# A shorter opening of maxima in a fused attention and mixture-of-experts layer: two heads in place of three

## What was changed

Two heads (24 pieces) are done before chunk 0. Chunks 0 to 5 hold six pieces each, and from chunk 6 on each holds four as before; from there the number of pieces done at each chunk is the same in both versions. A table says in which chunk each head's maxima are turned: heads 0 to 2 before the opening's second half, in chunk 0 and in chunk 2, head 3 in chunk 4, head 4 in chunk 6. The piece that takes the bank of the turned maxima waits for ScalarE's copy. ScalarE's copy of head 1's row, which stood ahead of all exponentials, now stands behind the first one.

```diff
-        LEAD = 9
-        GROUPS = 3 * NH
+        FIRST = 2 * NP_
         LAST = NC_ * NP2
+        STARTS = [FIRST + min(6 * c, 4 * c + 12) for c in range(LAST + 3)]
+        TURNS = [[i for i in range(1, NH) if NP_ * (i + 1) <= STARTS[c] and (c == 0 or NP_ * (i + 1) > STARTS[c - 1])]
+                 for c in range(LAST + 2)]
+
+        TURNED_IN = {0: NP_ + 2}
+        for c in range(LAST + 2):
+            for i in TURNS[c]:
+                TURNED_IN[i] = STARTS[c] + (2 if STARTS[c] % NP_ == 0 else 1)
+        ROW_OF = {number: i for i, number in TURNED_IN.items()}
...
             row(0)
-            row(1)
             for c in range(LAST):
-                m, k, grp = c // NC_, c % NC_, LEAD + c
+                m, k = c // NC_, c % NC_
                 exp(c, 0, 0)
-                if grp % 3 == 0 and grp <= GROUPS:
-                    row(grp // 3 - 1)
+                for i in TURNS[c]:
+                    row(i)
                 exp(c, 0, 1)
...
-                if n == 2 and i > 0:
-                    pe.wait_ge(row_done, i)
-                elif NP_ * i + n > 2:
-                    pe.wait_ge(s_taken, NP_ * i + n - 2)
+                if number in ROW_OF:
+                    pe.wait_ge(row_done, ROW_OF[number] + 1)
+                elif number > 2:
+                    pe.wait_ge(s_taken, number - 2)
...
-            for grp in range(LEAD):
-                if grp % 3 == 0 and grp > 0:
-                    turn(grp // 3 - 1)
-                for j in range(4):
-                    piece(grp, j)
+            for n in range(FIRST):
+                if n == NP_:
+                    turn(0)
+                piece(n)
             for c in range(LAST + 2):
-                grp = LEAD + c
-                ahead, turning = grp < GROUPS, grp % 3 == 0 and grp <= GROUPS
                 if c >= 2:
                     values(c - 2, 0)
                     values(c - 2, 1)
-                if turning:
-                    turn(grp // 3 - 1)
+                for i in TURNS[c]:
+                    turn(i)
                 banks = [(part, x) for part in range(len(PARTS[c % NC_])) for x in range(2)] if c < LAST else []
-                for j in range(4):
+                ahead = list(range(min(STARTS[c], NP_ * NH), min(STARTS[c + 1], NP_ * NH)))
+                for j in range(max(4, len(ahead))):
                     if j < len(banks):
                         scores_T(c, *banks[j])
-                    if ahead:
-                        piece(grp, j)
+                    if j < len(ahead):
+                        piece(ahead[j])
```

More of the change, by code:

```diff
@@ L392, in row @@
                     act.wait_ge(row_in[i % 4], 16 * (i // 4))
-                act.activation(neg_row[i % 4][:, :], ps_s[2][0:KB, 0:P], ACT.Copy, scale=-1.0).then_inc(row_done, 1)
+                act.activation(neg_row[i % 4][:, :], ps_s[TURNED_IN[i] % 3][0:KB, 0:P], ACT.Copy, scale=-1.0).then_inc(row_done, 1)
             def exp(c, part, x):
@@ L450, in _, with piece @@
         def _(pe):
-            def piece(grp, j):
-                i, n = grp // 3, 4 * (grp % 3) + j
+            def piece(number):
+                i, n = number // NP_, number % NP_
                 t, k0, w, diag = PIECES[ORDER[i % 2][n]]
@@ L468, in turn @@
             def turn(i):
+                at = TURNED_IN[i]
                 pe.wait_ge(max_done, i + 1)
-                pe.transpose(ps_s[2][0:KB, 0:P], mx[i % 2][:, :], ident[:]).then_inc(turned, 1)
+                if at % NP_ != 2:
+                    pe.wait_ge(s_taken, at - 2)
+                pe.transpose(ps_s[at % 3][0:KB, 0:P], mx[i % 2][:, :], ident[:]).then_inc(turned, 1)
             def scores_T(c, part, x):
```

## The computation

```python
qkv = (x @ w_qkv).reshape(b, s, 3, HEADS, HEAD_DIM)
q, k, v = qkv[:, :, 0] / sqrt(HEAD_DIM), qkv[:, :, 1], qkv[:, :, 2]
scores = einsum('bqhd,bkhd->bhqk', q, k)
scores = where(causal_mask, scores, NEG)
attn = softmax(scores, axis=-1)
out = einsum('bhqk,bkhd->bqhd', attn, v).reshape(b, s, HIDDEN)
```

## Where the time went without the edit

| what | before |
|---|---|
| median of three runs | 1314.18 us (1310.91 to 1314.88) |
| profiled execution, its own time | 1311.88 us |
| profiled execution, span | 1310.3 us |
| TensorE busy over the span | 1037.5 us (79%) |
| VectorE busy over the span | 652.7 us (50%) |
| TensorE busy, 300 to 400 us (inside attention) | 99.61 us of 100 |
| VectorE busy, the same stretch | 61.41 us of 100 |
| piece matmuls (L462), busy, count | 142.6 us, 384 |
| reductions of pieces (L443), busy, count | 196.6 us, 384 |
| exponentials (L402), busy, count | 156.4 us, 320 |

### One profiled run, no edit

How to read it: one execution, slowest core, us unless ns; L and a number is a source line. 1 busy time by engine, 2 the same in 40 slices (tenths; PEclk the granted TensorE clock), 3 DMA queues, 4 the chain that set the end, 5 groups by cost and what they waited for, 6 DMA issues and landing times. The chain is left out here.

```text
span 1310.3 us, 19843 instructions
## 1 busy us (share of the span) xinstructions
PE 1037.5 (79%) x5066; PEld 751.5 (57%) x5067; DVE 652.7 (50%) x1262; ACT 523.4 (40%) x971; POOL 459.1 (35%) x387
## 2 busy tenths in 40 slices
PE   6999699999999997267705987999999999997000
PEld 5777455555555553155503865878778778885000
DVE  3333365565656660265694433444344444444677
ACT  2121014545555454133421423565555565553111
POOL 4000101121111212000044776376764676422774
PEclk9999859999999999587956998999999999999555
DMA  8333562665646543634064978577765676532886
GB/s 308 123 115 119 152 139 84 183 157 165 180 144 183 158 134 100 203 101 118 25 264 176 344 274 321 183 248 251 276 218 202 247 269 243 193 112 94 242 293 220
DMA packets 97603, 247.65 MB, mean 189 GB/s; under 512 B 13264, under 2 KB 13776, under 8 KB 93328
## 3 DMA queue, kind: packets, MB, share of 16 engines
q1 hardware_dynamic: 81696, 161.60, 38.8%
q0 software_dynamic: 15856, 85.47, 18.5%
HBM read 144.92 MB, written 101.97 MB: 188 GB/s over the span
## 5 line engine op out<-in xcount | busy, mean ns | idle before, releaser
L1111 POOL TENSOR_TENSOR expert_w_lo<-w_raw,expert_w_hi 128x3072 fp32r<-128x3072 f32 x31 | 211.2, 6814 | 158.5 <-ACT expert_w_hi L1187 158.4
L443 DVE TENSOR_REDUCE mx<-ps_s 128x1 f32<-128x512 f32 (+3 forms) x384 | 196.6, 553 | 123.5 <-PE ps_s L462 94.7
L402 ACT ACTIVATE probs<-ps_st 128x512 f32<-128x512 f32 (+1 forms) x320 | 156.4, 551 | 163.6 <-PE ps_st L482 163.5
L105 PE MATMUL ps_gu<-expert_w_hi,xT_hi 128*128 (+1 forms) x384 | 153.0, 399 | 5.7 <-POOL expert_w_lo L1111 2.2
L375 POOL TENSOR_SCALAR_AFFINE_SELECT probs<-probs 128x256 f32<-128x256 f32 x128 | 51.2, 406 | 299.5 <-ACT probs L402 297.7
L1264 DVE TENSOR_SCALAR gu<-ps_gu 128x512 f32<-128x512 f32 x96 | 66.3, 691 | 176.1 <-PE ps_gu L105 176.1
L462 PE MATMUL ps_s<-ks,qs 96*128 96x512 f32 (+3 forms) x384 | 142.6, 396 | 14.1 <-DVE mx L435 12.9
L105 PE MATMUL ps_gu<-expert_w_hi,xT_lo 128*128 (+1 forms) x384 | 151.7, 395 | 0.0
L105 PE MATMUL ps_gu<-expert_w_lo,xT_hi 128*128 (+1 forms) x384 | 150.8, 393 | 0.0
L503 PE MATMUL ps_o<-probs,vs 128*64 128x512 f32 (+3 forms) x768 | 146.6, 503 | 0.0
L482 PE MATMUL ps_st<-qs,ks 97*128 97x512 f32 (+3 forms) x384 | 137.1, 395 | 1.3 <-ACT probs L402 1.3
(11 more groups left out here) (190 smaller groups left out, 1809.7 us busy)
## 6 DMA issues: line engine op xcount, KB each, us to landing
w_raw<-in_weights_dram POOLq DMA_DIRECT2D x30, 1536.0 KB, 7.0
xs<-zeros SPq DMA_DIRECT2D x32, 784.0 KB
xt<-xs SPq DMA_DIRECT2D x98, 256.0 KB, 2.8
ys<-y SPq DMA_DIRECT2D x96, 256.0 KB, 2.2
qs<-q_hi SPq DMA_DIRECT2D x64, 128.0 KB, 3.2
ks<-k_hi SPq DMA_DIRECT2D x64, 128.0 KB, 3.4
w_raw<-in_weights_dram SPq DMA_DIRECT2D x3, 1536.0 KB, 16.7
ys<-zeros_e POOLq DMA_DIRECT2D x9, 512.0 KB, 7.4
```

The lines of the kernel that those rows point to most:

```text
L105: mm = pe.matmul(out, l, r, start=(first and n == 0), stop=(last and n == len(pairs) - 1))
L402: act.activation(probs[x][k % 3][:, lo:lo + n], ps_st[u % 3][:, 0:n], ACT.Exp).then_inc(exp_done, 1)
L443: dve.tensor_reduce(out, ps_s[n % 3][:, 0:w], AX.X, ALU.max).then_inc(s_taken, 1)
L1111: pool.tensor_tensor(w_lo[:, slot[q]], w_raw[q % RAW][:], f32(w_hi[:, slot[q]]), ALU.subtract).then_inc(w_low, 1)
```

## Measured

Change in run time: +0.34%.

| | before | after |
|---|---|---|
| median of 20 runs each | 1310.95 us | 1316.20 us |
| range | 1308.84 to 1314.88 | 1311.37 to 1318.95 |
| ratio after / before | | 1.0034, 95% interval 1.0024 to 1.0043 |
| profiled execution, span | 1310.3 us | 1312.7 us |

The kernel became slower by 0.34%, about 4.5 us by the ratio; the two medians lie 5.25 us apart. The forecast was 1316 us, +1.9 us on a median of 1314.18 us from three runs; with twenty runs that median came out at 1310.95 us, so the forecast step was less than half of the real one although the absolute number fits.

A forecast was written before the change was run, and what follows sets the result against it. TensorE was taken to bound attention; VectorE's reductions, the half clock and row transfers the opening. Early start -5.4, second row +3.2, pieces +2.6, VectorE and turns +1.5 sum to +1.9 us: 1316 us, range 1312 to 1320.

The forecast's parts named there:

- 1316 us: Whole kernel after the change: forecast time 1316 us, range 1312 to 1320, from a sum of +1.9 us.
- The first row's transfer is stuck behind the head loads, so the first transposed score starts 5.4 us earlier, not at once: Opening: DMA engines stay busy with loads until about 180.6 us, so the first transposed score starts at 181.5, 5.4 us earlier.
- The second row gives 3.2 us back: Opening: the second head's transposed score waits until 4.2 us after the first, where 1.0 is usual, costing 3.2 us.
- The pieces fall under the full clock and cost 0.23 us each, 2.6 us in all: Chunks 0 to 5: twelve moved 512-column pieces take 0.23 us each on TensorE at full clock, adding 2.6 us.
- Six pieces in short chunks may add 1.5 us through VectorE: Short chunks 3 and 5: VectorE needs about 0.5 us per piece; six pieces and the turns may add about 1.5 us.
- The low stretch after TensorE's last pause is as long again: After TensorE's last pause: the low clock lasts some 11 us as before, so the moved pieces run at full clock.
- Within 0.3% as the likeliest case: Whole kernel: time within 0.3% of before, chance 0.75, against slower 0.17 and faster 0.08.

## Review

### Why the prediction was right in direction and short in size

**The main cause.** The moved pieces cost TensorE as much in the chunks (5.60 us) as the shorter opening gives back (5.02 us), so there was nothing to win, and the change adds a wait of 2.42 us that did not exist before: the second head's row. The third head's pieces had hidden that row: turned maxima, ScalarE's copy, transfer, and only then the second head's first score. With two heads in the opening that chain stands open, and lengthened, because the copy was put behind the first exponential. In the changed kernel TensorE waits 4.7 us for rows (2.50 for the first head's, 2.20 for the second's), in the kernel before not at all. With that one copy put ahead of the first exponential the time went from 1.0034 to 1.0006 of before (interval 0.9997 to 1.0015): no loss that can be measured is left. VectorE's pace is the second, separate cost: with the reductions of the first chunks shortened alone the ratio was 1.0014, with both edits 0.9992.

**The bill, from attention's first piece to the first transposed score of chunk 6.** The clock rose at different moments in the runs, so the stretch at the low clock (1.2 GHz) is counted half and called full-clock time. The second head's first score comes 2.60 us earlier (5.02 less 2.42). Against that stand 3.33 us of TensorE time for twelve moved pieces (both versions compared with shortened reductions), 2.27 us for which VectorE's reductions hold TensorE (what shortening them took off the changed kernel), and 0.33 us for a slightly longer stretch at the low clock. Together +3.33; the traces show +3.35.

Point by point:

- *The first row's transfer is stuck behind the head loads, so the first transposed score starts 5.4 us earlier, not at once.* Right: 5.02 us earlier, with 2.50 us of waiting for that transfer. It was issued at 172.64 us and released TensorE at 180.64, about 1.1 us after the loads had left the DMA engines.
- *The second row gives 3.2 us back.* Right in mechanism, a little too large: 2.42 us, since issue, transfer and release took 1.85 us after the copy where 2.65 were assumed.
- *The pieces fall under the full clock and cost 0.23 us each, 2.6 us in all.* This is the first term that was too small (twelve times 0.23 is 2.76; the 2.6 went by 0.22). Read in full-clock time, with VectorE's share removed on both sides, a piece costs 0.28 us, 3.33 us in all. The 0.23 us had been read from one 512-column piece between two transposed scores. Two pieces in three carry a mask matmul as well, and a piece that follows another costs more: in the changed kernel with short reductions a 512-column piece with its mask took 0.33 us from start to start (203.00 to 203.33 below). Why it takes that long is not shown.

```profile
203.00 0.45 PE L471 MATMUL ps_s<-ks,qs 96*128 96x512 f32 x1
203.29 0.23 PE L474 MATMUL ps_s<-mask,ident_b 128*128 128x128 bf16 x1
203.33 0.66 PE L471 MATMUL ps_s<-ks,qs 96*128 96x512 f32 x2
```

- *Six pieces in short chunks may add 1.5 us through VectorE.* Right in mechanism, too small: 2.27 us, and in all of the chunks 2 to 5, not only in the short ones. After the traces I swung to the other side and took this for the main cost, about 4.4 us; the shortened reductions put that right.
- *The low stretch after TensorE's last pause is as long again.* Nearly: 11.55 us before, from the first score of chunk 0, and 11.21 us after, from the end of the second wait. If the length counts from the pause and not by the work done, a piece put into the low stretch pushes other work under the full clock and so costs only its full-clock time; the bill adds up on that reading, but lengths from 9.80 to 13.09 us in the seven profiled runs do not prove it.
- *Within 0.3% as the likeliest case.* Missed narrowly: 0.34%, with an interval (0.24 to 0.43%) that holds the line. The forecast sum was +1.9 us, the profile's is +3.35 and the timed difference about +4.5 us. The second row was taken 0.8 us too dear, the early start 0.4 us too large; the pieces were taken 0.7 us and VectorE's pace 0.8 us too cheap, and the 0.33 us of longer low clock had no term. The profile's sum and the timed difference differ by 1.1 us, which stays unexplained in detail: the ratio's interval (3.1 to 5.6 us) holds both, and the profiled execution of before took 0.9 us more than its median, that of after 1.8 us less.
- *1316 us.* That this stands beside the measured 1316.20 us is luck. The three runs it started from had a median of 1314.18 us, twenty runs one of 1310.95; a base 3.2 us too high and a step over 3 us too small between the medians (1.8 against 5.25) cancelled.

### What to carry to other kernels

Before shortening a prologue, list what it was hiding: here a four-step chain (transpose, copy, transfer, first use) had been free, and the shorter prologue laid it bare. Put the first link of such a chain ahead of everything on its engine; one line's order on ScalarE was worth 0.28% here, and 0.22% with the reductions shortened. Work moved from an idle-ridden prologue into a stage in which the engine is busy 99% of the time is paid there in full, and in rows longer than the number of buffers it can also pay the consumer's pace: six pieces in a chunk behind three banks cost 2.27 us so, four nothing that could be measured.

### What the runs showed of the hardware that I had not expected

The moment at which TensorE's clock rose moved between kernels with the same TensorE program. Three pairs differ only in the length of VectorE's reductions, and the low stretch after TensorE's last pause was 11.55 us in the kernel before and 9.80 us with its reductions shortened; 11.21 and 13.00 us in the changed kernel; 12.86 and 13.09 us in the changed kernel with the second head's row copied first. Half of such a shift shows up in any distance measured across it: in the kernel before with shortened reductions it looked like a gain of 0.86 us that the median of ten executions did not confirm. The rows are the low stretches of the changed kernel and of the kernel before, both with shortened reductions:

```profile
185.31:198.31 13.00, 13.00 (x37) 7.09 (x38) 2.64 (x12) 4.21 (x8) 0.00 (x0) 0.50 0.00 0
```

```profile
186.28:195.08 8.80, 8.80 (x27) 4.77 (x27) 1.80 (x8) 4.74 (x9) 0.00 (x0) 0.50 0.28 92
```

The first begins at the end of the last pause, the second 1.00 us after it. TensorE was busy throughout both, and neither edit touches a matmul. The Trainium skill (TensorE: Matmul & The Clock Gate, Part 1) says that the moment varies from run to run, by about 0.5 us either way. Here it moved by up to 1.79 us within a pair, more than that; no kernel was profiled twice, so the spread of a single kernel is not shown.
